# Second attention as one chain of 32 key-head steps, each query head in its own row group

### What is the reference?

```python
def _L1_xattn_ref(q, k, v):          # q (4,256,256); k = v = ctx (4,256,64)
    NUM_Q_HEADS, NUM_KV_HEADS = 32, 8
    ...
    qh = q.reshape(B, S, KV, G, D).transpose(0, 2, 3, 1, 4)
    kh = k.reshape(B, S, KV, D).transpose(0, 2, 1, 3)
    vh = v.reshape(B, S, KV, D).transpose(0, 2, 1, 3)
    scores = jnp.einsum('bkgsd,bktd->bkgst', qh, kh) / scale
    weights = jax.nn.softmax(scores, axis=-1)
    out = jnp.einsum('bkgst,bktd->bkgsd', weights, vh)
    return out.transpose(0, 3, 1, 2, 4).reshape(B, S, E)

x = x + tanh(g_xattn[1]) * _L1_xattn_ref(_layernorm(x), ctx, ctx)
x = x + tanh(g_ffn[1]) * _L1_ffn_ref(_layernorm(x), ...)   # route to 2 of 16 experts, capacity 128
```

### What does the change do?

The bands are gone. A matmul of t1 or s2 takes the 24 or 32 rows of one head alone, and its keys straight from kT, which holds them in each of the four row groups. All batches are one unrolled chain of 32 steps (batch and key head); s2 runs four steps behind t1, and pv one step behind s2. A step's maxima are two reduces of 1024 columns over two banks in place of four of 512; a step's exponentials are four of 512 columns, one for each head, in place of two of 1024. The scores have two banks in place of four, the pv results of two steps share a bank and are copied in one go, and one bank serves all turns, on ScalarE for both query turns. The copies of values and queries into staging buffers on GpSimd are gone. All expert weights are loaded at once, after the sparse FFN.

```diff
-Q1_BANK = 1
+MAX_BANKS = [(1, 2), (5, 6)]
+SCORE_BANKS = (3, 4)
+PV_BANK, TURN_BANK = 0, 7
+XT3_BANK = (2, 5)
+LAG = 4
 SIM_BANK = [6, 7, 6, 6]
...
-            with sp.Fori(0, 2) as b:
-                for j in range(4):
-                    bands(b + 2, j, bands1, "bands1_ld", (s["t1_mm"], 32 * (b + 1) + 8 * (j + 1)))
-                    bands(b + 1, j, bands2, "bands2_ld", (s["s2_mm"], 16 * b + 4 * (j + 1)))
...
-            load_experts(0, 13, "ld_wx0")
-            sp.wait_ge(s["s2_mm"], 16 * B)
-            load_experts(13, NE + 1, "ld_wx1")
...
+            sp.wait_ge(s["x1_ready"], NC)
+            sp.wait_ge(s["hs_made"], 4 * B)
+            sp.wait_ge(s["down_mm"], 2 * B)
+            sp.dma_start(wx[:, :, 0:WX + D], a["wx"]).then_inc(s["ld_wx"], 16)
+            sp.dma_start(wx[0:IR, :, WX + D:], a["w2r"]).then_inc(s["ld_wx"], 16)
+            sp.wait_ge(s["pv_mm"], STEPS)
...
+            def pack_queries(i):
+                q, j = i // 4, i % 4
+                if q >= 1:
+                    pool.wait_ge(s["q2_tr"], i - 3)
                 heads = slice(8 * j, 8 * j + 8)
-                if j > 0 or not (isinstance(q, int) and q == 0):
-                    pool.wait_ge(s["q_ready"], 4 * q + j)
-                xq = xn[:, ds(CB * q, CB), 64 * j:64 * j + 64]
-                src = xq.rearrange("p c (h d) -> p c h d", h=8)
-                pool.tensor_copy(qs[:], xq).then_inc(s["q_set"], 1)
-                for i in range(2):
-                    pool.tensor_copy(qpk[:, :, heads, 8 * i:8 * i + 8], src).then_inc(s["q_hi"], 1)
-                pool.wait_ge(s["q_set"], 4 * q + j + 1)
-                pool.wait_ge(s["q_hi"], 8 * q + 2 * j + 1)
-                pool.tensor_tensor(qpk[:, :, heads, 16:24], qs[:].rearrange("p c (h d) -> p c h d", h=8), qpk[:, :, heads, 0:8].bitcast(F32),
+                src = xn[:, CB * q:CB * q + CB, 64 * j:64 * j + 64].rearrange("p c (h d) -> p c h d", h=8)
+                for k in range(2):
+                    pool.tensor_copy(qpk[:, :, heads, 8 * k:8 * k + 8], src).then_inc(s["q_hi"], 1)
+                pool.wait_ge(s["q_hi"], 2 * i + 1)
+                pool.tensor_tensor(qpk[:, :, heads, 16:24], src, qpk[:, :, heads, 0:8].bitcast(F32),
                                    ALU.subtract).then_inc(s["q_ready"], 1)
 
-            def set_values(b, j):
...
+            def q1_copy(i):
+                j = i % 4
+                act.wait_ge(s["q1_tr"], i + 1)
+                if i >= 4:
+                    act.wait_ge(s["t1_mm"], 4 * (i - 3))
                 nc.scalar.copy(qT1[:, 2 * j:2 * j + 2, :],
-                               bank[7][:].rearrange("p (k t) -> p k t", k=2)).then_inc(s["q1_copied"], 1)
-
-            def q2_copy(q, j):
-
-                act.wait_ge(s["q2_tr"], 4 * q + j + 1)
-                par = q % 2
-                nc.scalar.copy(qT2[:, ds(par, 1), 2 * j:2 * j + 2, :],
-                               bank[7][:].rearrange("p (o k t) -> p o k t", o=1, k=2)).then_inc(s["q2_copied"], 1)
-
-            def exps(b, kv):
-                for tc in range(2):
-                    n = 16 * b + 2 * kv + tc
-                    act.wait_ge(s["s2_mm"], n + 1)
-
-                    nc.scalar.activation(ex[:, 2 * (kv % 2) + tc, :, :],
-                                         psum[:, 2 + 2 * tc:4 + 2 * tc, :].rearrange("p k (g t) -> p (k g) t", g=2),
-                                         ACT.Exp, scale=float(HD) ** -0.5).then_inc(s["exp_done"], 1)
-
-            def pv_copy(b, kv):
-                n = 8 * b + kv
-                act.wait_ge(s["pv_mm"], 2 * n + 2)
-                if kv >= 2:
-                    act.wait_ge(s["bt_tr"], 4 * b + kv // 2)
-                nc.scalar.copy(pvT[:, kv % 2, :], bank[6][:, 0:S]).then_inc(s["pv_copied"], 1)
+                               bank[TURN_BANK].rearrange("p (k t) -> p k t", k=2)).then_inc(s["q1_copied"], 1)
+            def q2_copy(i):
+                j = i % 4
+                act.wait_ge(s["q2_tr"], i + 1)
+                nc.scalar.copy(qT2[:, 2 * j:2 * j + 2, :],
+                               bank[TURN_BANK].rearrange("p (k t) -> p k t", k=2)).then_inc(s["q2_copied"], 1)
+            def weight_exp(k, g):
+                act.wait_ge(s["s2_mm"], G * k + g + 1)
+                nc.scalar.activation(ex[:, k % 2, g, :, :],
+                                     bank[SCORE_BANKS[g % 2]].rearrange("p (c t) -> p c t", c=CB),
+                                     ACT.Exp, scale=float(HD) ** -0.5).then_inc(s["exp_done"], 1)
+            def pv_copy(i):
+                act.wait_ge(s["pv_mm"], 2 * i + 2)
+                if i >= 1:
+                    act.wait_ge(s["bt_tr"], i)
+                nc.scalar.copy(pvT[:], bank[PV_BANK].rearrange("p (k t) -> p k t", k=2)).then_inc(s["pv_copied"], 1)
...
+            def attend(n):
+                k = n - LAG
+                if 0 <= k < STEPS:
+                    weight_exp(k, 0)
+                    weight_exp(k, 1)
+                if n % 2 == 1 and 0 <= (n - 3) // 2 < PAIRS:
+                    q2_copy((n - 3) // 2)
+                if n % 2 == 0 and 0 <= (n - LAG - 2) // 2 < PAIRS:
+                    pv_copy((n - LAG - 2) // 2)
+                if 0 <= k < STEPS:
+                    weight_exp(k, 2)
+                    weight_exp(k, 3)
+                if n % 2 == 0 and n // 2 + 1 < PAIRS:
+                    q1_copy(n // 2 + 1)
+            q1_copy(0)
+            for n in range(STEPS + LAG + 2):
+                attend(n)
+                if n == 0:
+                    act.wait_ge(s["x2_ready"], NC)
+                    norm(B - 1, "ln2")
+                if n == STEPS + 2:
+                    part_exp(0)
+                if n == STEPS + LAG:
                     part_log(0)
-                if b is not None:
-                    pv_copy(b, 7)
-                if between:
-                    part_root(0)
-            attend(None, 0)
-            with act.Fori(0, B - 1) as b:
-                attend(b, b + 1)
-            attend(B - 1, None, between=True)
+            part_root(0)
...
+            def row_max(n, half):
+                hd = G * (n % NKV) + 2 * half
+                b0 = MAX_BANKS[half][0]
+                dve.wait_ge(s["t1_mm"], 2 * n + half + 1)
+                V.tensor_reduce(mx[:, :, hd:hd + 2].rearrange("p c g -> p g c"),
+                                psum[:, b0:b0 + 2, :].rearrange("p g (c t) -> p g c t", c=CB),
+                                AX.X, ALU.max).then_inc(s["max_done"], 1)
+            def set_max(i):
+                heads = slice(8 * (i % 4), 8 * (i % 4) + 8)
+                dve.wait_ge(s["max_done"], 4 * i + 4)
                 V.tensor_copy(qpk[:, :, heads, 24], mx[:, :, heads]).then_inc(s["m_hi"], 1)
...
+            def attend(n):
+                i = (n - LAG - 4) // 2
+                steps = []
+                if n % 2 == 0 and 0 <= i < PAIRS:
+                    steps.append(lambda: bt_copy(i))
+                if i >= 0 and i % 4 == 3:
+                    steps += x3_steps(i // 4)[:3] if n % 2 == 0 else x3_steps(i // 4)[3:]
+                for half in range(2):
+                    if n < STEPS:
+                        row_max(n, half)
+                    for step in steps[2 * half:2 * half + 2] if half == 0 else steps[2:]:
+                        step()
+                if n % 2 == 1 and n < STEPS:
+                    set_max(n // 2)
...
+            for n in range(STEPS + LAG + 4):
+                attend(n)
+                if n == 0:
+                    last_hidden(0)
+                if n == STEPS:
+                    early_turns(0)
+                if n == STEPS + 2:
+                    early_logs(0)
+            softplus(0)
...
+            turned = [(s["silu_done"], 4 * B)]
+            def turn_bank(copied, count):
+                pe.wait_ge(*turned[-1])
+                turned.append((s[copied], count))
...
+            def t1(n, half):
+                q, kv = n // NKV, n % NKV
+                if n >= 1:
+                    pe.wait_ge(s["max_done"], 2 * n - 1 + half)
+                if n % 2 == 0 and half == 0:
+                    pe.wait_ge(s["q1_copied"], n // 2 + 1)
+                for c in range(CB):
+                    for g in (2 * half, 2 * half + 1):
+                        rows = slice(HW * g, HW * g + QROWS)
+                        mm = M.matmul(bank[MAX_BANKS[half][g % 2]][:, S * c:S * c + S], qT1[rows, kv, c * P:c * P + P],
+                                      kT[rows, kv, S * q:S * q + S], start=True, stop=True)
...
+            def s2(k, g):
+                b, kv = k // NKV, k % NKV
+                if G * k + g >= 2:
+                    pe.wait_ge(s["exp_done"], G * k + g - 1)
+                if kv % 2 == 0 and g == 0:
+                    pe.wait_ge(s["q2_copied"], k // 2 + 1)
+                rows = slice(HW * g, HW * g + HW)
+                for c in range(CB):
```

(258 more changed lines are left out.)

117 lines of the change are left out of this document (6 added, 111 removed).

### Where does the old version spend its time?

How to read it: one execution, slowest core, us unless ns; L and a number is a source line. 1 busy time by engine, 2 the same in 40 slices (tenths; PEclk the granted TensorE clock), 3 DMA queues, 4 the chain that set the end, 5 groups by cost and what they waited for, 6 DMA issues and landing times.

```text
span 403.2 us, 6465 instructions
## 1 busy us (share of the span) xinstructions
PE 338.2 (84%) x1912; PEld 229.7 (57%) x1912; DVE 264.8 (66%) x700; ACT 163.2 (40%) x271; POOL 118.2 (29%) x216
## 2 busy tenths in 40 slices
PE   3976989989896768899899989979944669999990
PEld 3444868878785644566566556657623325665550
DVE  4051599969978797777697778776267633544447
ACT  1555234361311012576656667657760402222101
POOL 3227439560207314111202120002003740232313
PEclk9995999999999695799999999999975668999996
DMA  5800000027993441123312221159750222232037
GB/s 171 325 0 2 1 0 2 0 111 320 190 208 81 99 98 33 28 61 72 77 37 67 59 62 36 26 189 408 138 207 29 108 86 67 74 94 78 28 95 248
DMA packets 25349, 40.47 MB, mean 100 GB/s; under 512 B 5197, under 2 KB 20376, under 8 KB 24686
## 3 DMA queue, kind: packets, MB, share of 16 engines
q1 hardware_dynamic: 23790, 36.51, 31.5%
q0 software_dynamic: 1536, 3.68, 2.5%
HBM read 18.54 MB, written 9.70 MB: 70 GB/s over the span
## 4 chain that ended last, share of the span: by engine, by line
PE 62%; DVE 22%; issue 4%; ACT 4%; POOL 3%; DMA 2%; SPq 1%; POOLq 0%; DVEq 0%; ACTq 0%
PE psum L1276 10%; PE psum L1210 9%; PE psum L1303 8%; PE psum L1430 7%; PE psum L1290 7%; DVE mx L831 4%; PE psum L1447 3%; PE psum L1259 3%; PE psum L1221 3%; PE psum L1446 3%; PE psum L1148 2%; PE psum L1314 2%; PE psum L1412 1%; DVE bn L695 1%; DMA lngb<-in_lngb 1%
## 5 line engine op out<-in xcount | busy, mean ns | idle before, releaser
L831 DVE TENSOR_REDUCE mx<-psum 128x2 f32<-128x512 f32 x128 | 85.9, 688 | 23.5 <-PE psum L1276 22.7
L1276 PE MATMUL psum<-bands,qT 128*128 128x512 f32 x128 | 62.1, 510 | 9.8 <-DVE mx L831 7.4
L581 ACT ACTIVATE ex<-psum 128x1024 f32<-128x1024 f32 x64 | 62.2, 1025 | 11.5 <-PE psum L1290 10.5
L1276 PEld LDWEIGHTS psum<-bands,qT 128*128 128x128 f32 x128 | 25.3, 204 | 37.4 <-DVE mx L831 29.1
L1290 PE MATMUL psum<-qT,bands 128*128 (+1 forms) x256 | 40.2, 292 | 1.6 <-ACT ex L581 0.8
L1303 PE MATMUL psum<-ex,vstat 128*32 128x256 f32 x512 | 38.6, 389 | 2.0 <-ACT pvT L590 2.0
L1290 PEld LDWEIGHTS psum<-qT,bands 128*128 128x128 f32 x256 | 35.7, 193 | 4.7 <-issue 1.9
L1210 PE MATMUL psum<-xnT,wg 128*128 128x256 f32 x128 | 32.6, 400 | 2.7 <-ACT xnT L477 2.7
L1221 PE MATMUL psum<-wd,hs 128*128 128x256 f32 x128 | 31.7, 395 | 0.6 <-DVE x L805 0.6
L1210 PE MATMUL psum<-xnT,wu 128*128 128x256 f32 x128 | 31.1, 387 | 0.0
L1210 PEld LDWEIGHTS psum<-xnT,wg 128*128 128x128 f32 x128 | 24.9, 199 | 7.2 <-ACT xnT L477 3.8
(11 more groups left out here) (181 smaller groups left out, 587.7 us busy)
## 6 DMA issues: line engine op xcount, KB each, us to landing
bands<-kT SPq DMA_DIRECT2D x128, 64.0 KB, 2.0
wx<-in_wx SPq DMA_DIRECT2D x1, 6240.0 KB, 21.8
kT<-kT SPq DMA_DIRECT2D x16, 256.0 KB, 5.0
xbuf<-bands SPq DMA_DIRECT2D x1, 2176.0 KB, 6.6
etok<-xbuf SPq DMA_DIRECT2D x16, 136.0 KB, 2.1
ypair<-bands SPq DMA_DIRECT2D x1, 2048.0 KB, 13.0
yg<-ypair SPq DMA_DIRECT2D x8, 256.0 KB, 4.5
wx<-in_wx SPq DMA_DIRECT2D x1, 1920.0 KB, 7.7
```

The lines of the kernel that those rows point to most:

```text
L581: nc.scalar.activation(ex[:, 2 * (kv % 2) + tc, :, :], psum[:, 2 + 2 * tc:4 + 2 * tc, :].rearrange("p k (g t) -> p (k g) t", g=2), ACT.Exp ...
L831: V.tensor_reduce(mx[:, sc, hd:hd + 2], bank[i % 2].rearrange("p (g t) -> p g t", g=2), AX.X, ALU.max).then_inc(s["max_done"], 1)
L1276: M.matmul(bank[i % 2], qT1[:, kv, sc * P:sc * P + P], bands1[:, kv, 2 * half:2 * half + 2, :], start=True, stop=True).then_inc(s["t1_mm"], 1)
```

### How long did it take before?

| | |
|---|---|
| timed, median of 3 | 405.25 us |
| profiled execution, span | 403.2 us |
| PE busy | 338.2 us (84%), 1912 matmuls |
| DVE busy | 264.8 us (66%), 700 instructions |
| ACT busy | 163.2 us (40%), 271 instructions |
| POOL busy | 118.2 us (29%) |
| row maxima on DVE | 128 reduces 512 wide, 85.9 us, idle 23.5 us before them |
| exponentials on ACT | 64 of 1024 wide, 62.2 us |
| bands<-kT | 128 DMAs of 64 KB, 2.0 us to landing |
| chain that ended last | PE 62%, DVE 22%, issue 4%, ACT 4% |

### What was predicted before the run?

TensorE bounds the attention stage, working 31.12 of 33 us for eight steps. Fill 15, 28 steps 106 and drain 20 us make 141 against 165, a gain of 24: 381 us, range 368 to 393.

### What happened to the run time?

Change in run time: +6.1%.

The changed kernel takes 429.59 us (median of 4, 428.77 to 433.99) against 404.65 us before (median of 4): a ratio of 1.061, 95% interval 1.056 to 1.066. The profiled execution spans 427.0 us, 23.8 us more than the 403.2 us before. The forecast was 381 us.

What follows compares the result with a forecast made beforehand.

Steps and rivals of the forecast that it cites:

- a fill of 15 us: Start of the attention chain: four steps on VectorE's 2.6 us with the last hidden unit's update, 15 us.
- 28 steps of 3.8 us: Full steps of the attention chain: 3.8 us each with hand-overs, 106 us together.
- a drain of 20 us: End of the attention chain: four score-only steps, three layer norms and turns, 20 us.
- the first and the last pass before: Second attention before the change: first pass (32 us) and last (34 us) of five leave most engines half used.
- The reduce: VectorE in an attention step: one 1024-wide reduce takes an estimated 1.22 us, two take 2.45.
- the exponential: ScalarE in an attention step: each 512-wide exponential costs like the 512-wide cast, 0.59 us, four a step.
- 3.1 and 3.2 us: Whole attention step: VectorE some 3.1 us with copy back, maxima and update; ScalarE 3.2 us with exponentials and copies.
- TensorE's 3.9 us a step: TensorE in an attention step: same columns as before, 3.9 us, less whatever head rows overlap.
- The way to lose: Attention steps: sparser short matmuls leave TensorE at half clock, 5.5 us a step, about 430 us; slower by over 1%: 0.06.
- the clock of 0.66 in the first pass before: First attention pass before the change: TensorE was in part at half clock, 0.66, cited for the way to lose.
- The overlap of row groups: TensorE's score matmuls: whatever head rows overlap comes off its 3.9 us a step; no size given.

### Why was the prediction wrong?

**The gain at the full clock: near in its sum, by errors that cancel.** The forecast was a fill of 15 us, 28 steps of 3.8 us or 106 us, and a drain of 20 us, 141 in all, and 381 us for the kernel. The changed kernel with every score matmul on all 128 rows, its order, reduces and exponentials as changed, had a fill of 14.2 us, 101.8 us for the 28 steps and 25.3 us from the last reduce to the last update (248.7 to 274.0), 141.3 in all, and took 379.1 us against 405.1 us before. The steps came out 4 us shorter than forecast and the drain 5 us longer, so that the sum fits by luck in part. The whole change is worth 26 us as long as the clock is full; how much of that is due to the lag of four steps, and how much to the wider reduces, the banks and the rest, was not taken apart. (That kernel sums four heads, so it shows the price and is no replacement.) The forecast's reason, that the first and the last pass before left most engines half used, holds in part only: TensorE was busy for 25.23 of 32 and 28.62 of 34 us there, VectorE for 25.71 and 17.09.

**The costs on VectorE and ScalarE: right for one instruction.** The reduce was put at 1.22 us and took 1.225; the exponential at 0.59 us and took 0.595. For a whole step the forecast had 3.1 and 3.2 us; with all rows the two engines were busy for about 2.8 and 2.9 us a step, which changed nothing, as TensorE had no idle time.

**TensorE's step: wrong, and this step decided the result.** The forecast kept TensorE's 3.9 us a step "less whatever head rows overlap", that is, at the full clock (2.4 GHz) of the passes before. Measured was a granted clock of 0.50, 1.2 GHz, from 150 to 300 us, and a step of 5.28 us (28 steps in 147.9 us). The main cause is that both score products, the one for the maxima and the one for the exponentials, now use 24 or 32 of TensorE's 128 rows: with all rows put back and nothing else of the order touched, the clock was 1.00 through the steps and the time 379.1 instead of 429.6 us, 50.5 us less. So the 429.6 us are the 405 us before, less 26 us that the change gains at the full clock, plus 50.5 us for few rows at the half clock. The counter-run agrees: the kernel before, in its own order, with the operands of its two score products cut to the first 24 and 32 rows, fell to a clock of 0.50 to 0.54 and took 504.3 us instead of 405. In that run every score matmul uses the same row group, so the overlap of row groups is not what keeps the clock down. Nor are zeros: the kernel before ran at 1.00 though three quarters of each head's band were zeros. With one of the two products on all rows the changed kernel took 390.4 us (the product for the exponentials) and 399.3 us (that for the maxima), one execution each. Why few rows keep the clock at half, these runs do not show.

Where the half clock costs is seen in the trace of the changed kernel beside that with all rows, from start to start of the pieces of TensorE's stream. Changed kernel:

```profile
218.70 1.11 PE L1237 MATMUL psum<-ident,pvT 128*128 128x128 f32 x4
219.75 0.79 PE L1204 MATMUL psum<-kT,qT 24*128 24x256 f32 x4
220.34 0.62 PE L1216 MATMUL psum<-qT,kT 32*128 32x256 f32 x4
220.89 1.93 PE L1227 MATMUL psum<-ex,vpack 128*32 128x256 f32 x16
222.76 0.80 PE L1216 MATMUL psum<-qT,kT 32*128 32x256 f32 x4
223.35 0.63 PE L1204 MATMUL psum<-kT,qT 24*128 24x256 f32 x4
223.91 0.75 PE L1181 MATMUL psum<-identr,qpk 128*128 128x128 f32 x4
224.60 0.79 PE L1204 MATMUL psum<-kT,qT 24*128 24x256 f32 x4
```

All rows:

```profile
199.62 0.46 PE L1183 MATMUL psum<-identr,qpk 128*128 128x128 f32 x4
199.92 0.71 PE L1206 MATMUL psum<-kT,qT 128*128 128x256 f32 x4
200.46 0.65 PE L1218 MATMUL psum<-qT,kT 128*128 128x256 f32 x4
200.94 0.47 PE L1183 MATMUL psum<-identr,qpk 128*128 128x128 f32 x4
201.34 1.07 PE L1229 MATMUL psum<-ex,vpack 128*32 128x256 f32 x16
202.34 0.74 PE L1218 MATMUL psum<-qT,kT 128*128 128x256 f32 x4
202.92 0.65 PE L1206 MATMUL psum<-kT,qT 128*128 128x256 f32 x4
203.40 0.60 PE L1239 MATMUL psum<-ident,pvT 128*128 128x128 f32 x4
203.76 0.72 PE L1206 MATMUL psum<-kT,qT 128*128 128x256 f32 x4
```

The four score pieces of a step take 0.59, 0.55, 0.59 and 0.56 us on few rows at half clock, and 0.54, 0.48, 0.58 and 0.48 us on all rows at full clock: row groups overlap, which gives most of the halved clock back. The matmuls whose form the change left alone pay. The 16 of the value product (pv) take 1.87 instead of 1.00 us. Turns are transposes by TensorE; in two steps there are three sets of four: two sets of the queries, 0.69 instead of 0.30 to 0.40 us each, and one of the pv results, 1.05 instead of 0.36 us. That is about 1.2 us of turns a step instead of 0.5. Together 0.2 + 0.9 + 0.7 = 1.8 us a step in these few steps, beside 5.28 - 3.64 = 1.64 us on average over the 28.

**The way to lose: named rightly and weighed wrongly.** The forecast gave as the strongest opposite case that the short matmuls leave TensorE at the half clock, with 5.5 us a step and about 430 us. Measured were 5.28 and 429.6; that the total agrees so closely is luck, for the steps were 6 us shorter than in that case and the drain 7 us longer (27.3 us, not 20). It got one chance with all other ways to lose, 0.06. Its only evidence, the clock of 0.66 in the first pass before, did not bear on few rows: that pass used all rows, and TensorE was idle there for 6.8 of 32 us. In the changed kernel TensorE was busy for 20.00 of 20.00 us, and busy time did not bring the clock. The Trainium skill, "TensorE: Matmul & The Clock Gate", Part 1, says that the gate follows how busy the engine has lately been, with 1.2 and 2.4 GHz as its two states. The trace agrees on the two states, as every long stretch stands at 0.50 or 1.00; on busy time it does not, where that is the profile's: a PE row of 100% stood beside 0.50 for over 100 us (160 to 280 us), and the measurement decides.

**The overlap of row groups: mentioned, not priced.** At the half clock eight matmuls of the maxima product on all rows took 2.00 us (155.51 to 157.51), in the kernel with that product alone on all rows:

```profile
155.51 2.08 PE L1206 MATMUL psum<-kT,qT 128*128 128x256 f32 x8
157.51 0.80 PE L1218 MATMUL psum<-qT,kT 32*128 32x256 f32 x4
```

Eight score matmuls of the changed kernel, at the same clock, took 1.14 us. The Trainium skill, "TensorE: Matmul & The Clock Gate", Part 3, says that matmuls in distinct row groups run concurrently; the trace agrees, at about 1.75 times here, with the heads taken in pairs. At the full clock it would have been a further gain: with a block of 24 full-row matmuls put ahead of the fifth step, the few-row chain ran at 1.00 for 45 us and took 3.33 us a step, against the 3.57 us of all rows in mid-chain (224 pv instructions in 50 us).

**Not the cause:** the loading of all expert weights at once runs from 140 to 170 us in the changed kernel and in the 379 us one alike, and what follows the attention took 103.8 us before and after (403.2 - 299.4 and 427.0 - 323.2).

### What carries over to other kernels?

Before matmuls with full rows and zero bands are cut to row groups, ask what else shares TensorE's stream: the overlap gains only on the cut matmuls, while a clock that stays at half is paid by every other matmul of the stage. Read the granted clock beside PE's busy time, for a PE at 100% and 0.50 looks like a plain compute limit and hides a lost half of the rate. Price a lower clock as a case of its own, with a chance that isn't small, when a change takes rows from a large share of the matmuls; here leaving either one of the two score products on all rows was enough for 1.00 through most of the chain, in one execution each.

### What did the runs show that was not expected?

Few-row matmuls neither forbid nor hold the full clock: behind a block of 12.3 us of full-row matmuls, the same chain ran at 1.00 from 157 to about 202 us, at 0.50 until about 237, and at 1.00 again to 270. Two executions took 400.3 and 421.9 us, and only the first of them was profiled. Without the block it stayed at 0.50 from 146 to 306 us. Even with the price of the block both were faster than the 429.6 us without it. What made the clock fall near 202 us and rise near 237 us stays open.
